# First batches of an attention kernel: statistics, turns and GpSimd's prologue in another order

**Profiler page.** One profiled execution on the slowest core, in us unless ns is written; L12 is line 12 of the kernel. 1 busy time (PEld: TensorE's weight loads), 2 busy tenths in 40 slices (PEclk: granted clock), 3 DMA queues, 4 the chain that ended last, 5 costly groups with the idle time before them and its releaser, 6 DMA issues. The chain is left out here.

```text
span 1025.5 us, 22828 instructions
## 1 busy us (share of the span) xinstructions
PE 938.5 (92%) x7535; PEld 788.2 (77%) x7535; DVE 720.4 (70%) x2185; ACT 519.0 (51%) x1497; POOL 469.5 (46%) x659
## 2 busy tenths in 40 slices
PE   2999999999999889797999999999999984499997
PEld 1888888888888778685888989988988972256664
DVE  2789999999998665665566766776766665555453
ACT  1788888888888676653334443333443313111211
POOL 6576776777675557753122212122312222334532
PEclk9999999999999899998999999999999995599999
DMA  9201001000100102216300003400000007311110
GB/s 272 90 19 36 19 19 35 20 19 19 35 3 3 60 33 75 86 52 167 118 1 1 1 4 118 121 1 19 19 2 1 1 1 273 124 36 39 40 36 8
DMA packets 39540, 51.90 MB, mean 51 GB/s; under 512 B 6027, under 2 KB 35488, under 8 KB 39426
## 3 DMA queue, kind: packets, MB, share of 16 engines
q1 hardware_dynamic: 37410, 45.82, 14.3%
q0 software_dynamic: 2016, 4.64, 1.6%
HBM read 46.74 MB, written 4.62 MB: 50 GB/s over the span
## 5 line engine op out<-in xcount | busy, mean ns | idle before, releaser
L622 ACT ACTIVATE cx<-cT,nmax 112x375 f32<-112x375 f32 x256 | 153.3, 601 | 11.1 <-DVE nmax L814 8.9
L806 DVE CUSTOM_DVE_ANT_0 cT<-ps,maskf 112x375 f32<-112x375 f32 x256 | 127.9, 540 | 11.0 <-PE ps L341 10.2
L354 PE MATMUL pt<-ident,cx 112*125 112x112 f32 x768 | 122.7, 283 | 3.3 <-DVE eT L822 1.7
L2020 POOL TENSOR_TENSOR tr<-hT,wihT 128x448 f32<-128x448 f32 x24 | 28.0, 1169 | 212.8 <-ACT wihT L1716 212.8
L354 PEld LDWEIGHTS pt<-ident,cx 112*125 112x125 f32 x768 | 100.7, 188 | 26.5 <-issue 17.4
L1689 ACT ACTIVATE e<-pc,nb,kr 125x112 f32<-125x112 f32 x144 | 62.1, 442 | 53.1 <-DVE nb L1799 53.1
L2214 PE MATMUL e_ph<-e_up,e_xT 128*128 x168 | 80.9, 606 | 1.7 <-DVE e_xT L2437 1.7
L932 DVE SCALAR_TENSOR_TENSOR x_ext<-ps,gates,x_ext 112x256 f32<-112x256 f32 x128 | 53.0, 476 | 40.0 <-PE ps L516 40.0
L1559 PEld LDWEIGHTS pc<-qT,cT 128*125 128x125 f32 x576 | 68.2, 188 | 3.3 <-ACT e L1689 1.2
L1570 PE MATMUL pu<-cx,e 125*112 125x257 f32 x288 | 70.3, 382 | 0.1
L1559 PE MATMUL pc<-qT,cT 128*125 128x112 f32 x576 | 68.5, 272 | 1.3 <-ACT e L1689 1.0
(11 more groups left out here) (348 smaller groups left out, 2723.2 us busy)
## 6 DMA issues: line engine op xcount, KB each, us to landing
e_up<-in_up_dram SPq DMA_DIRECT2D x8, 1024.0 KB, 14.5
ctxT<-in_ctxT_dram SPq DMA_DIRECT2D x16, 375.0 KB, 2.9
cx<-in_ctx_dram SPq DMA_DIRECT2D x48, 125.0 KB
cT<-in_ctxT_dram SPq DMA_DIRECT2D x16, 375.0 KB
rows<-in_ctx_dram SPq DMA_DIRECT2D x12, 375.0 KB
down<-in_down_dram SPq DMA_DIRECT2D x8, 512.0 KB, 7.3
down<-in_w_dram SPq DMA_DIRECT2D x2, 1024.0 KB, 12.7
x_rows<-x_ext SPq DMA_DIRECT2D x4, 455.0 KB, 3.4
```

The source lines that it names most:

```text
L354: m = pe.transpose(pt[:KP, j % 2, kt * S:(kt + 1) * S], ex[:, i % RING, kt * KP:(kt + 1) * KP], ident[:S, :S])
L622: act.activation(ex[:, i % RING, :], sm[:, i % RING, :], ACT.Exp, bias=nmax[par][:, i % H:i % H + 1], accum_out=esum[par][:, h:h + 1]).the ...
L806: dve.tensor_tensor_reduce(sm[:, i % RING, :], ps[:S, j, 0:KEYS], maskf[par][:], 1.0, -3.4028234e38, ALU.mult, ALU.max, mx[par][:, i % H:i ...
```

**Timings so far.**

- time, median of 3 (lowest, highest): 1027.66 us (1027.02, 1028.11)
- the profiled execution: time, span: 1027.4 us, 1025.5 us
- TensorE (PE) busy: 938.5 us, 92% of the span
- VectorE (DVE): 720.4 us, 70%
- ScalarE (ACT): 519.0 us, 51%
- GpSimd (POOL): 469.5 us, 46%
- the first 25 us: PE, DVE, ACT, POOL busy: 5.17, 5.27, 4.19, 16.43 us
- GpSimd on one batch: root, two instructions; xn: 0.25 and 0.59; 1.26 us
- ctx_hi and ctx_lo; q_hi and q_lo: 0.81 and 1.64; 0.69 and 1.28 us
- maskf; cn (centroid roots), two instructions: 0.49; 0.23 and 0.56 us
- issue to landing, 0 to 4.5 us: x of batches 0 and 1, ctxT, mask: 2.7, 3.4, 3.7 us
- from 45 to 200 us: PE busy: 153.29 of 155 us

**Task.**

```python
x = x + L0_xattn(layernorm(x), ctx, ctx, mask, ...)
x = x + L0_ffn(layernorm(x), ...)      # 8 experts, top 2
x = x + L1_xattn(layernorm(x), ctx, ...)  # 3 rounds of slot attention with a GRU
x = x + L1_ffn(layernorm(x), ...)      # 8 experts, 1 of them

# L0_xattn(q, k, v, mask, ...)
qh = einsum('bsd,hdk->bhsk', q, Wq) + bq
kh = einsum('bsd,hdk->bhsk', k, Wk) + bk
vh = einsum('bsd,hdk->bhsk', v, Wv) + bv
scores = where(mask, einsum('bhsk,bhtk->bhst', qh, kh) / 4, -1e-6)
out = einsum('bhst,bhtk->bhsk', softmax(scores), vh)
return out.reshape(b, s, 256) @ Wo + bo
```

**Patch.** TensorE waits for one count fewer of made, turns batch 0 of x and multiplies it by Wq ahead of its periods. ScalarE copies the turned batch 0 ahead of its copies of the weights, and its first copies of values wait for the memsets of v. VectorE takes the statistics of batches 0 and 1 ahead of the low parts of the weights. GpSimd's periods below zero are written out as a list in another order, and the memsets of v stand in it behind the work on x of batch 1.

```diff
--- before.py
+++ after.py
@@ -537,8 +537,10 @@
                                   start=(o == 0), stop=(o == DC - 1))
             m.then_inc(folded, 1)
 
-        pe.wait_ge(made, 11)
+        pe.wait_ge(made, 10)
+        turn_x(0)
         pe.wait_ge(w_in, 16 * NW)
+        queries(0)
         pe.wait_ge(w_lo, 2)
         for b in PERIODS:
             k = 4 * b
@@ -565,7 +567,8 @@
             turn(k + 2, 0)
             score(k + 3)
             turn(k + 2, 1)
-            turn_x(b + 2)
+            if b > -2:
+                turn_x(b + 2)
             keys(b + 1, 0)
             turn(k + 2, 2)
             attend(b, 0)
@@ -578,7 +581,8 @@
             keys(b + 1, 1)
             turn(k + 3, 2)
             turn(k + 3, 3)
-            queries(b + 2)
+            if b > -2:
+                queries(b + 2)
         gated_bias(B - 3)
         logits(B - 2)
         attend(B - 1, 1)
@@ -657,6 +661,8 @@
             if not is_batch(b):
                 return
             act.wait_ge(*pf_done(f"V{n}", b))
+            if b < 2 and n == 0:
+                act.wait_ge(made, 11)
             src, dst = bank(f"V{n}", b), v[b % 2]
             nt = 2 if n == 0 else 1
             to = dst[:, 2 * n:2 * n + nt, :].rearrange("k t (g q d) -> k (t g) q d", q=4, d=DK)[:, :, 0:4:3, :]
@@ -725,6 +731,7 @@
         def second_hi(es):
             act.activation(w2s[0][:, es, :], w2[:, es, :], ACT.Copy).then_inc(w_hi, 1)
 
+        x_up(0)
         act.wait_ge(w_in, 16 * NW)
         for parts, whole in ((wks, wk), (wvs, wv)):
             act.activation(parts[0][:], whole[:], ACT.Copy).then_inc(w_hi, 1)
@@ -751,7 +758,8 @@
             gate_exp(b - 2)
             copy(k + 2, 1)
             exp(k + 2, 3)
-            x_up(b + 2)
+            if b > -2:
+                x_up(b + 2)
             keys_up(b + 1, 0)
             keys_hi(b + 1, 0)
             exp(k + 3, 0)
@@ -992,6 +1000,8 @@
         dve.wait_ge(shifted, 3)
         dve.tensor_copy(shiftq[:], shift[:, 0:1].to_broadcast([P, S])).then_inc(made, 1)
         dve.wait_ge(x_in, 16)
+        stats(0)
+        stats(1)
         for n, (parts, whole) in enumerate(((wks, wk), (wvs, wv))):
             dve.wait_ge(w_hi, n + 1)
             dve.tensor_tensor(parts[1][:], whole[:], parts[0][:].bitcast(F32), ALU.subtract).then_inc(w_lo, 1)
@@ -1032,7 +1042,8 @@
             mask_max(k + 3, 3)
             copy(k + 2, 2)
             negate(k + 3, 2)
-            stats(b + 3)
+            if b > -2:
+                stats(b + 3)
             copy(k + 2, 3)
             gates_up(b - 2)
             mask_max(k + 4, 0)
@@ -1276,11 +1287,23 @@
         for part in (*ctxs[0], *ctxs[1]):
             pool.memset(part[:, :, KEYS:KW].bitcast(F32), 0.0)
         pool.memset(onesk[:], 1.0)
+        root(0)
+        normalise(0)
+        split(0)
+        root(1)
+        normalise(1)
         pool.wait_ge(made, 10)
         for par in range(2):
             m = pool.memset(v[par][:], 0.0)
         m.then_inc(made, 1)
-        for b in PERIODS:
+        part_queries(0)
+        split_queries(0)
+        keys_lo(0, 0)
+        convert(0)
+        centroid_roots()
+        root(2)
+        split(1)
+        for b in range(B):
             keys_lo(b, 1)
             norms(b - 2)
             part_queries(b + 1)
@@ -1289,8 +1312,6 @@
                 bias(b)
             normalise(b + 2)
             split_queries(b + 1)
-            if b == -1:
-                centroid_roots()
             convert(b + 1)
             root2(b - 1)
             normalise2(b - 1)
```

**Effect.** Run time stayed within half a per cent, down by 0.49%.

| | before | after |
|---|---|---|
| time, median of 11 runs each (lowest, highest) | 1026.43 us (1023.57, 1028.11) | 1021.14 us (1018.47, 1023.17) |
| ratio after / before, 95% interval | | 0.9951 (0.9939 to 0.9964) |
| the profiled execution: time, span | 1027.4, 1025.5 us | 1022.05, 1020.1 us |
| first score matmul of batch 0 starts | 25.49 us | 20.54 us |
| second group of scores starts | 30.35 us | 25.47 us |

The ratio means 5.0 us of 1026.43; on the 1027.66 us from which the prediction started it gives 1022.6 us, against 1022.7 predicted. The interval reaches from 3.7 to 6.3 us, so an agreement to 0.1 us is closer than the runs can show. The busy time of no engine changed by more than 1.2 us, as the page after shows (engine, busy us, share of the span, instructions).

The account below looks back on a forecast made before the run. The prediction took GpSimd's chain to bound the start and TensorE the attention after it. First score 5.4 us earlier, less 0.4 us for small waits: 1027.66 - 5.0 = 1022.7 us, range 1021.3 to 1025.8.

Parts of the forecast that it names:

- GpSimd's list sets the start: Before the first score matmul: GpSimd is the chain from about 7.4 us to k_lo's end, at 19.9 us against 25.35.
- The length of the list: GpSimd's pieces from ctx_hi to k_lo, by their durations before the change, with gaps: 12.5 us, from 7.4 to 19.9 us.
- The second root: On GpSimd's list, between ctx_lo and the second xn: 0.9 us.
- the allowance of half a microsecond for gaps: Gaps between the pieces of GpSimd's list: half a microsecond within its 12.5 us.
- the 0.4 us taken off for small waits: At the start: first score 5.4 us earlier, less 0.4 us for small waits, so a gain of 5.0 us.
- the second split and the centroid roots, moved behind k_lo, cost nothing: GpSimd behind k_lo: split with root 3.4 us, centroid roots 0.8; end near 24.7 us, about when ACT has k_hi.
- the gain reaches the end: Attention to end: TensorE, busy 153.29 of 155 us, is the limit, so the first score's gain lasts unless a wait intervenes.
- The rival of a slow pace up to the same absolute time: First keys and scores: TensorE stays slow until the same absolute time, giving back up to 2.7 us; no separate chance given.
- The rival of a worse order in every period: Attention: period 0's order of waits repeats in all 16 periods at 0.4 us each, for 1029 us; slower had 0.04.

**Why the prediction was right.**

The forecast was that the first score matmul would come about 5 us earlier, because VectorE's early statistics let GpSimd's serial list start earlier, and that this would reach the end unshortened: 1027.66 - 5.0 = 1022.7 us. Measured was a ratio of 0.9951 (0.9939 to 0.9964), or 5.0 us, with an interval from 3.7 to 6.3. The main cause is that the batches' statistics stood behind the splits of the weights on VectorE and left GpSimd, whose work leads to the first score, idle for 5.01 us; with them ahead, and GpSimd's list in an order that never waits, the first score starts at 20.54 instead of 25.49 us.

- **That GpSimd's list sets the start: right.** From 7.83 to 20.39 us it works without a wait. With the memsets of v (2.69 us) taken off that stretch the first score came 1.43 us earlier still, and the span of the trace was 1.3 us shorter; the timed runs, with a ratio of 0.9947 against 0.9951, don't resolve it.
- **The length of the list: 12.5 us said, 12.56 measured, with errors inside that cancel.** The second root took 1.72 us to the start of xn instead of 0.9, beside VectorE's splits wk_lo and wv_lo; the allowance of half a microsecond for gaps and shorter pieces elsewhere took that up. The list started at 7.83 us, when the mask had landed, and not at 7.4, so it ended at 20.39 and not at 19.9 us. The gain in the first score was 4.95 us, not 5.4; the 0.4 us taken off for small waits covered it, though what it covered was a late landing and a stretched root. That the sum came out to 0.1 us is in part luck.
- **That the second split and the centroid roots, moved behind k_lo, cost nothing: right.** They ended at 25.27 us; ScalarE's k_hi of the second half was ready at 25.31.
- **That the gain reaches the end: right.** The distance from the first score to the first GELU of the next stage was 326.9 us before and 326.3 after, and between 326.8 and 327.5 in the five traces of kernels with a part of the change, whatever the start (325.3 in a second trace of the whole change, at a higher granted clock past 330 us). So no loss of a microsecond on the way is seen, and half a microsecond is within the scatter of these traces. TensorE is busy for 153.56 of the 155 us from 45 to 200 us, so no slack there could swallow the gain.
- **The rival of a slow pace up to the same absolute time: not so.** A score group took 0.55 us in the first scores and 0.34 from the second on, both before and after, and that second one came at 30.35 and at 25.47 us: it moved by 4.88 us with the work. In all eight traces it came 4.6 to 5.3 us behind the first score, whether that was at 19.11 or at 25.57 us. The granted clock reads 1.00 from the start in the profiles of both kernels, but key matmuls of 376 columns stood 0.31 us apart in the slow part, 1.2 columns per ns, and 0.17 us apart past 60 us; by that spacing the slow part is the 1.2 GHz level. The Trainium skill, "TensorE: Matmul & The Clock Gate", section "Part 1: The HAM clock gate", has a clock that is low by default and that TensorE's activity raises from 1.2 to 2.4 GHz; the two traces agree, as the rise came 4.88 us earlier when the work did.
- **The rival of a worse order in every period: not so**, by the same 326.3 us for the whole of the attention, against 326.9 before; 0.4 us in each of 16 periods would have made it 6.4 us longer.

What the forecast left unsaid is how the parts share the gain. Everything but the statistics gave nothing (first score 25.57 us, ratio 0.9995), since the new list puts the memsets of v (2.69 us) on GpSimd's chain and saves about as much elsewhere on it. The statistics alone gave 1.84 us in one trace and 3.35 in another. With GpSimd's new list as well, but the early turn undone, it was 4.33 us (21.16). The turn added the last 0.62 us by freeing the buffer of xn sooner. The new list matters as it does xn of batch 1 ahead of qm: with the statistics alone TensorE's keys waited 3.76 us for a turn that waits for xn, that waits for the queries. The shares hold for parts added in this order; no run had the early statistics and the early turn with GpSimd's old list.

**What to carry to other kernels.**

A gain at the start of this kernel, whose bulk is bound by one full engine, was worth its full size (4.95 us at the first score, 5.0 in the time). In a kernel like it, write down the serial list of the engine that leads to the first dense work and look for what keeps it idle. The parts of such a reordering depend on one another, and a part that shows no gain can hide a gain and a loss of one size: first let the list start, then order it so that what another engine waits for comes first, then move filler, such as memsets, into the idle time that is left, which here brought the first score 1.43 us further forward. A step whose start depends on two engines' instructions meeting or missing one another should be looked at in two traces before it is given a number.

**What the runs showed of the hardware.**

**VectorE and GpSimd held one another up.** The same subtraction on VectorE, wv_lo, took 0.68 us before the change, with GpSimd idle, and 1.83 us with the statistics alone moved, beside GpSimd's pow and ctx_hi; wk_lo took 0.69 us before and 1.86 us after, beside ctx_lo. The Trainium skill, "SBUF — State Buffer", section "SBUF: two separate sides", puts this down to a port pair that the two share under an exclusive lock, held for a whole instruction, when VectorE reads two inputs from SBUF or runs in a mode that uses two ports. The traces agree: in all five that have a stretched subtraction, it ended 0.54 or 0.55 us behind the end of a GpSimd instruction that had started ahead of it or during it (wv_lo at 11.69 us, ctx_hi at 11.14; wk_lo after the change at 10.92, ctx_lo at 10.37), which fits a wait for that end and not a lower pace. After the change it was:

```profile
9.06 1.86 DVE L1007 TENSOR_TENSOR wk_lo<-wk,wk_hi 128x512 fp32r<-128x512 f32 x1 [2.26 <-ACT wk_hi L737]
10.84 0.68 DVE L1007 TENSOR_TENSOR wv_lo<-wv,wv_hi 128x512 fp32r<-128x512 f32 x1
```

It goes the other way too: beside wv_lo, which had started first and took its 0.68 us, GpSimd's pow took 0.86 us instead of 0.59. bvb, a copy with one input, went from 0.29 to 1.43 and 1.72 us with the statistics alone moved.

**Two executions of one kernel differ by more than the change's parts.** The whole change had spans of 1020.1 and 1016.7 us with the same first score (20.54, 20.53 us). The busy time by stretch shows a different granted clock in the stages behind the attention. First trace of the whole change:

```profile
330.00:400.00 70.00, 63.91 (x462) 54.70 (x460) 43.36 (x128) 46.52 (x116) 42.85 (x50) 0.93 0.17 56
420.00:440.00 20.00, 14.95 (x82) 13.61 (x80) 10.01 (x26) 8.79 (x26) 14.21 (x12) 0.83 0.43 128
```

Second trace:

```profile
330.00:400.00 70.00, 61.63 (x479) 53.07 (x479) 46.34 (x134) 48.48 (x120) 44.03 (x53) 1.00 0.17 57
420.00:440.00 20.00, 14.93 (x90) 13.46 (x90) 12.10 (x31) 9.32 (x28) 14.10 (x14) 0.91 0.42 121
```

At 0.93 and 0.83 TensorE spent part of these stretches at the lower level, where its work thins out at the change of stages: in the first trace the granted clock was 0.50 from 340 to 345 us, behind 5 us in which TensorE was busy for 3.46, and in the second it stayed at 1.00 there. The mean granted clock of a run went with its time: of the kernel before, runs at 0.967 took 1023.0 to 1025.4 us and those at 0.961 1027.1 to 1028.6 us on one chip. That is why a median of six runs is no measure of a half microsecond here. The start of a marked instruction near the change is a better one (20.54 and 20.53 us for the whole change), but it too moved between two traces of one kernel, by 1.5 us with the statistics alone.
